# Cross attention: x rows and key context loaded in the preceding step, and an empty unit before the values

## The diff under test

The loads of `x_rows` and `ctx_k` leave `load_rows`. They are issued by `load_next` in the step before, after the store of the output and before the shift rows of the lower half, once the last key product of that step has been taken from `misc`; the first step issues its own. `load_rows` (residual rows and value context) is always the first thing in the step. The three value products begin one unit later, so that unit 17 has no use of `misc`, and ScalarE takes the last of them after the loop over the units.

```diff
                 if self.B:
-                    u += [("max_rows0", 0, 16, 1), ("v", 0, 17, 2), ("v", 1, 19, 2), ("v", 2, 21, 2)]
+                    u += [("max_rows0", 0, 16, 1), ("v", 0, 18, 2), ("v", 1, 20, 2), ("v", 2, 22, 2)]
                 self.todo = u
...
-            def load_rows(st):
-
-                wait(sp, misc_taken, st.uses, passed["sp"])
+            def load_first(st):
+
                 if st.A:
                     sp.dma_start(x_rows[:, :], x_in[st.b(3)]).then_inc(x_rows_in, 16)
                     sp.dma_start(ctx_k[:, :], ctx_t[st.b(3)]).then_inc(ctx_k_in, 16)
+
+            def load_next(st):
+
+                if st.A:
+                    wait(sp, misc_taken, st.used("k", NCH - 1), passed["sp"])
+                load_first(Step(st.n + 1))
+
+            def load_rows(st):
+                wait(sp, misc_taken, st.uses, passed["sp"])
                 if st.D:
                     sp.dma_start(x_res[:, :], x_in[st.b(-1)]).then_inc(x_res_in, 16)
...
             def body(st):
 
-                filling = st.b(0) < 0
-                if not filling:
-                    load_rows(st)
+                if st.n == -3:
+                    load_first(st)
+                load_rows(st)
                 if st.C:
                     load_shift(st, 0, 1)
                 if st.L:
                     store_q(st)
                     store_k(st)
-                if filling:
-                    load_rows(st)
...
                 if st.D:
                     wait(sp, x_new_ready, st.count(-1, 1, 1), passed["sp"])
                     sp.dma_start(x_out[st.b(-1)], x_new[:, :]).then_inc(out_stored, 16)
+                load_next(st)
                 if st.B:
                     load_shift(st, 1, 0)
...
                         exponentials(st, 2 * u + 1)
+                for name, c in st.after(UNITS):
+                    take_misc(st, name, c)
```

## The computation

```python
q = (x @ Wq).reshape(B, N, HEADS, hd).transpose(0, 2, 1, 3)
k = (context @ Wk).reshape(B, M, HEADS, hd).transpose(0, 2, 1, 3)
v = (context @ Wv).reshape(B, M, HEADS, hd).transpose(0, 2, 1, 3)
scores = jnp.einsum('bhid,bhjd->bhij', q, k) * scale
...
attn = jax.nn.softmax(scores, axis=-1)
out = jnp.einsum('bhij,bhjd->bhid', attn, v)
out = out.transpose(0, 2, 1, 3).reshape(B, N, DIM)
return out @ Wo
...
x = _layernorm(x + _L0_xattn_ref(x, ctx_768, mask_BxS2_bf1, ...), axis=-1)
```

## Baseline

| | before |
|---|---|
| median of three runs | 3877.64 us (3843.37 to 3878.17) |
| profiled execution: own time, span | 3859.7 us, 3857.8 us |
| granted TensorE clock over the span | 0.899 |
| PE busy | 3194.4 us (83%) |
| DVE, ACT, POOL busy | 2560.9, 2097.1, 1013.5 us |
| key context load (`xa_ctx_k`), each | 541.5 KB, 6.5 us from issue to landing |

### Its profile

How to read it: one execution, slowest core, us unless ns; L and a number is a source line. 1 busy time by engine, 2 the same in 40 slices (tenths; PEclk the granted TensorE clock), 3 DMA queues, 4 the chain that set the end, 5 groups by cost and what they waited for, 6 DMA issues and landing times. The chain is left out here.

```text
span 3857.8 us, 114321 instructions
## 1 busy us (share of the span) xinstructions
PE 3194.4 (83%) x45355; PEld 2338.7 (61%) x45355; DVE 2560.9 (66%) x3986; ACT 2097.1 (54%) x4956; POOL 1013.5 (26%) x1240
## 2 busy tenths in 40 slices
PE   7894889998998998973338885689998998999996
PEld 5663666666666666652237774466666666666664
DVE  5654776666766776748864655667676766776773
ACT  5552566666666666662214341366665666666665
POOL 3232323322332332201100001323322332232210
PEclk9996999999999999996668786799999999999998
DMA  0004556556555555520010000666556555665642
GB/s 21 14 17 94 115 125 123 112 116 125 120 115 124 122 118 119 118 44 13 27 45 9 16 12 23 137 121 125 110 115 126 119 111 117 124 117 114 129 79 61
DMA packets 288582, 346.89 MB, mean 90 GB/s; under 512 B 138770, under 2 KB 201274, under 8 KB 287962
## 3 DMA queue, kind: packets, MB, share of 16 engines
q1 hardware_dynamic: 281530, 336.70, 42.1%
q10 hardware_dynamic: 6560, 3.28, 0.3%
HBM read 248.69 MB, written 90.73 MB: 88 GB/s over the span
## 5 line engine op out<-in xcount | busy, mean ns | idle before, releaser
L580 DVE TENSOR_REDUCE xa_max_parts<-xa_m_bank 100x2 f32<-100x964 f32 x1536 | 1732.7, 1156 | 792.1 <-PE xa_m_bank L387 789.4
L491 ACT ACTIVATE xa_probs<-xa_s_bank 128x400 f32<-128x400 f32 x3072 | 1469.0, 505 | 775.8 <-PE xa_s_bank L401 716.2
L401 PE MATMUL xa_s_bank<-xa_q_exp,xa_kop 128*128 128x200 bf16 x6144 | 941.7, 256 | 13.6 <-ACT xa_probs L491 11.6
L387 PE MATMUL xa_m_bank<-xa_kop,xa_q_max 128*100 128x482 bf16 x3072 | 916.9, 382 | 5.4 <-DVE xa_max_parts L580 4.1
L401 PEld LDWEIGHTS xa_s_bank<-xa_q_exp,xa_kop 128*128 128x128 bf16 x6144 | 508.6, 100 | 397.5 <-issue 131.5
L420 PE MATMUL xa_o_bank<-xa_probs,xa_v_op 128*9 128x100 f32 x24576 | 699.4, 256 | 0.0
L420 PEld LDWEIGHTS xa_o_bank<-xa_probs,xa_v_op 128*9 128x9 f32 x24576 | 508.2, 93 | 151.6 <-issue 105.4
L615 POOL TENSOR_TENSOR xa_rstd<-xa_var_eps,xa_expo 100x1 f32<-100x1 f32 x64 | 34.9, 545 | 1217.8 <-DVE xa_var_eps L567 1217.8
L387 PEld LDWEIGHTS xa_m_bank<-xa_kop,xa_q_max 128*100 128x100 bf16 x3072 | 334.1, 129 | 25.1 <-DVE xa_max_parts L580 16.1
L371 PE MATMUL xa_misc<-xa_wv,xa_ctx_v 96*128 96x128 f32 x1536 | 254.3, 288 | 49.2 <-DVE xa_shift L534 48.4
L371 PEld LDWEIGHTS xa_misc<-xa_wv,xa_ctx_v 96*128 96x128 f32 x1536 | 217.3, 191 | 104.0 <-DVE xa_shift L534 63.7
(11 more groups left out here) (223 smaller groups left out, 3518.9 us busy)
## 6 DMA issues: line engine op xcount, KB each, us to landing
k_scratch<-xa_kparts SPq DMA_DIRECT2D x128, 541.5 KB, 6.0
xa_kop<-k_scratch SPq DMA_DIRECT2D x512, 135.4 KB
xa_kop<-k_scratch SPq DMA_DIRECT2D x512, 90.2 KB
xa_ctx_k<-ctx_t SPq DMA_DIRECT2D x64, 541.5 KB, 6.5
xa_ctx_v<-ctx_t SPq DMA_DIRECT2D x64, 541.5 KB, 7.8
xa_kop<-k_scratch SPq DMA_DIRECT2D x512, 45.1 KB
xa_q_max<-q_scratch SPq DMA_DIRECT2D x128, 75.0 KB, 3.8
xa_q_exp<-xa_shift SPq DMA_DIRECT2D x512, 0.8 KB
```

The source lines that it names most:

```text
L387: last = pe.matmul(m_bank[u % 2][0:Q, j, 0:MW], q_max[:, par, h, :], kop[:, par, h // 2, k0:k0 + MW], start=True, stop=True)
L401: last = pe.matmul(s_bank[s % 2][:, Q * j:Q * (j + 2)], kop[:, par, h // 2, 128 * t:128 * (t + 1)], q_exp[:, par, h:h + 2, :], start=True, ...
L491: nc.scalar.activation(probs[:, s % NP, :], s_bank[s % 2][:, 0:4 * Q], ACT.Exp, scale=SCALE).then_inc(exp_done, 1)
L580: nc.vector.tensor_reduce(parts[:, 2 * u:2 * u + 2], m_bank[u % 2][0:Q, :, 0:MW], AX.X, ALU.max).then_inc(max_taken, 1)
```

## Expected

TensorE was taken to set the pace in the two cross-attention stretches; 4.07 - 0.76 + 0.76 + about 1.8 - 0.1 gave 5.8 us a step, times 64 370 us, from 3877.64 us to about 3510 us, range 3450 to 3620.

## Measured

The edit saved 9.4% of the run time.

| | before | after |
|---|---|---|
| median | 3867.76 us (4 runs, 3843.37 to 3878.17) | 3501.01 us (4 runs, 3499.13 to 3506.15) |
| span of the profiled execution | 3857.8 us | 3497.4 us |
| granted TensorE clock over the span | 0.899 | 0.927 |
| PE busy | 3194.4 us (83%) | 3061.3 us (88%) |
| key context load, issue to landing | 6.5 us | 7.7 us |

The ratio is 0.9062 (95% interval 0.9013 to 0.9111): 9.4% faster. TensorE's busy time fell by 133 us although it has the same 45355 matmuls.

A forecast was written before the change was run, and what follows sets the result against it.

The forecast's parts named there:

- wait for x_rows: At the x_t transpose as a step begins: TensorE waits 4.07 us a step, 260.5 us in all, which goes.
- what stays at x_t: At the x_t transpose, one unit behind a transpose of the maxima: about 0.76 us a step was expected to stay.
- clock behind the wait: After the long stand: clock 0.50 for 3.6 us, work taking about 1.8 us at 1.00; about 1.8 us a step gained.
- value products: At the first value product: its wait for the split of the maxima, 48.4 us in all, 0.76 us a step, goes.
- new small waits: In each step: an allowance of 0.1 us taken off the gain.
- The way to a slower kernel: Keys ahead of shift rows delay the next step's first scores over 6 us, clock halved: about 3950 us; slower, chance 0.03.

## Review

### Why the prediction was right

The kernel became 9.4% faster, 3501.01 us against a forecast of 3510 us; a gain of 370 us was forecast, and 367 us were measured. The main cause is that TensorE, which sets the pace, no longer stands at the beginning of each step for the 50 KB of x_rows, and no longer runs at half clock behind that stand; with the loads moved and nothing else the kernel took 3581.74 us against 3861.15 us, 279 of the 360 to 367 us. With only x_rows moved and the keys left in their place, and the empty unit kept, it took 3490.59 us, so the keys have no part in the gain.

The forecast added up, for one step, the wait for x_rows, less a part that was to stay at its transpose x_t as a wait for the split of the maxima, the time lost to the lower clock, and the wait of the first value product. The mean full step (27 steps of the first attention) took 42.04 us before and 36.09 us after; 37.37 us with the loads moved and the value products left in their units; and 40.39 us in the kernel before with 11 useless products put into the wait for x_rows. By these runs the gain splits like this:

| part | forecast, us a step | measured, us a step | from |
|---|---|---|---|
| wait for x_rows | 4.07 | 3.02 net of what stays at x_t | 42.04 - 37.37 with the loads alone, less the clock's 1.65 |
| what stays at x_t | -0.76 | in the line above | |
| clock behind the wait | 1.8 | 1.65 | 42.04 - 40.39 with the wait filled with products |
| value products | 0.76 | 1.28 | 37.37 - 36.09, loads alone against the whole change |
| new small waits | -0.1 | in the lines above | |
| sum | 5.8 | 5.95 | 42.04 - 36.09 |

- The clock, which the forecast took from rows (0.50 for 3.6 us behind the wait, hence 1.8 us), was sized well, in part by luck: in the one step that it read the clock was at 0.50 for at least 4.35 us and the matmuls took 2.4 us longer than at 1.00, while 15 of the 27 steps lost about 1.5 us and three lost nothing. The kernel before with products put into the wait, nothing arriving sooner, kept the clock at 1.00 and took 101 us less. The Trainium skill, "TensorE: Matmul & The Clock Gate", section "What's actually happening", says that the gate's ratio is set by how busy the array has been recently; this run agrees, since only the idle time was filled.
- The wait for x_rows was sized too high for a full step: 4.07 us was the mean over 64 waits, but six of these, three while each attention's pipeline filled, were 11 to 15 us long, 80.2 of the 260.5 us, and the full steps of the first attention waited 3.05 us on average. Over the whole kernel the 260.5 us became 38.2 us of waits for x_rows in the fillings and 29.7 us for the split: 193 us net, where the forecast had 212.
- The value products were sized too low. The forecast took the matmul's idle time of 48.4 us; the empty unit is worth 81 us beside the loads (3581.74 less 3501.01), 1.28 us a step. Without it the first product stands 0.98 us at its weight load, of which 0.75 us show as idle time of the matmul, and the second and third wait another 0.16 and 0.15 us for ScalarE to empty the shared bank. In all the weight loads of these products stood 104.0 us before and 20.6 us after. With the products at the even units the weighted values of an odd unit run between one product and the next, and ScalarE has time.
- What was to stay at x_t, 0.76 us because it stands one unit behind a transpose of the maxima like the value product, is smaller: 0.52 us at the weight load and 0.08 us at the matmul in one step of the kernel after. The likeness failed in one point: in unit 1 the weighted values (0.87 us) follow the transpose of the maxima and cover most of the split, in unit 16 they don't. No run takes this remainder away, so what it still costs is not measured.
- The sum was multiplied by 64 full steps, 5.8 to 370 us. There are fewer full ones: the 54 counted give 320 us, the fillings 32 us and the draining steps 8 us. In the fillings x_rows came sooner, and part of that went into new waits, 16.8 us for the query rows and 18.1 us for the shift rows. There the change also puts the loads of the residual rows and the value context ahead of the stores; what that alone does was not tried.
- The way to a slower kernel, keys ahead of the shift rows, showed only in the fillings: 18.1 us in the two, nothing over 0.7 us in a full step.

So the mechanism held, and the errors in the terms of the step (the wait for x_rows too high, the value products too low) and in the number of steps nearly cancelled: the forecast total is better than its parts. What the runs don't tell is why x_rows took 4.38 us from issue to use on average in the kernel before. In one wait for it the DMA engines were busy throughout, at 205 GB/s; whether the last key group ahead of it or the other loads beside it held it up was not tried; once the load comes a step earlier it no longer matters.

### What to carry to other kernels

Where an in-order engine sets the pace and a small load is issued only when its step begins, issue it as soon as its buffer is free; the large load beside it may have slack enough to stay. Price a stand of TensorE twice, for the wait and, where the granted clock falls behind it, for the matmuls at the lower clock, and take the wait from the full steps, not from a mean that holds the filling. Read the idle time of the weight load beside that of the matmul: a wait of the weight load can hide in the busy time of the matmuls.

### What the runs showed of the hardware

Doing useless products in a wait made the kernel before 2.6% faster, 3760.59 us against 3861.15 us, by the clock alone. And the profile's busy time of TensorE holds waits: with the loads alone the same 578 matmuls read 36.53 us of busy time at clock 1.00, with the whole change 35.98 us at clock 1.00. The Trainium skill, "Perfetto Trace Analysis", section "Tensor Engine Instruction (MATMUL, LD_WEIGHTS)", says that the end of a matmul in a profile is an estimate; no run here shows how it is made, but the pair differs without any change in the matmuls themselves, and where a weight load stood 0.16 us the matmuls beside it show no gap. That the mean clock of a whole step came out as 1.00, 0.96 or 0.92, with nothing between in the 27 steps read of the kernel before, was not expected either.
